# Transfers in steps, casts in smaller units and a block-diagonal W product in a recurrent layer with a memory

### Which function is being tuned?

```python
xn = layernorm(x)                                   # x: 16 x 2048 x 1024
# recurrent part: 16 heads of 64, chunks of C = 64 tokens, 32 chunks per sequence
q, k, v = xn @ Wq.T, xn @ Wk.T, xn @ Wv.T;  k = k / norm(k)
per chunk:
    attn = softmax(mask(q @ k.T / 8));  out = attn @ v + 0.1 * q @ M
    for each token t of the chunk:
        M = M - alpha * (M @ k_t) k_t.T + beta * v_t k_t.T
s = out @ Wo.T
# feed-forward part on the 512 tokens of each sequence with the highest router score:
# rmsnorm, causal attention, W_out, rmsnorm, silu(h @ W1.T) * (h @ W2.T) @ W3.T; the result replaces their rows of xn
g = silu(that)
y = x + s * g
```

### What was edited?

The transposing transfers go out one per chunk (`load_window_part`), each after a level of that chunk has been issued by PE (`behind`); in the second loop the stores and loads of the last tiles are spread over the levels too. The casts become 98 units (nearly all 128 rows of 1024 columns) in place of 42 pieces, and up to three of them per chunk are issued ahead of GpSimd's multiplications. `ka` is written as 128x128 blocks that hold the two heads' keys on the diagonal and zeros elsewhere, so that it has twice the elements, and W comes from 8 matmuls over 128 rows in place of 16 of 64x64. The counting of ranks uses one buffer `cmp_t` in place of two.

```diff
+        ka_sb = [ar.al([128, NP, 2, C], BF16) for _ in range(2)]
         kT_sb = [ar.al([128, NP, C], BF16) for _ in range(2)]
         NUL_sb = [[ar.al([128, 3, NP, C], BF16) for _ in range(2)] for _ in range(2)]
         kn_sb = U_sb = [NUL_sb[i][0][:, 1, :, :] for i in range(2)]
@@ -231,7 +232,7 @@
         prod_t = [ar.al([128, D], BF16) for _ in range(2)]
         diag_t = [ar.al([128, 128], F32) for _ in range(4)]
         sbcast = ar.al([128, T], F32)
...
@@ -359,6 +363,22 @@
             e.wait_ge(*of("xnb", r, j))
             load(e, f"xb{j % 2}", xnb_dram[r, rows(j), :], xnb_t[j % 2][:], "xnb stored", r, j)
 
+        def load_window_part(e, r, w, kt):
+
+            if kt == 0:
+                for j in range(4 * w, 4 * w + 4):
+                    e.wait_ge(*of("xnb stored", r, j))
+                if w >= 3:
+                    e.wait_ge(*of("vproj mm", r, WIN * (w - 2) - 1))
+            sig.up(f"w{w}", e.dma_start(out=xnT[w % 3][:, kt, :], in_=xnb_dram[r, cols(w), rows(kt)],
+                                        transpose=True), 16)
+            if kt == 7:
+                sig.mark(("xnT", r, w), f"w{w}")
+
+        def behind(e, r, n, li):
+
+            e.wait_ge(*of("U mm", r, n, li))
+
         def load_window(e, r, w):
             for j in range(4 * w, 4 * w + 4):
...
@@ -384,14 +404,24 @@
                                          allow_slow_non_contiguous=True), 16)
             sig.mark(("idx", r), f"ix{r}")
 
-        def load_last(e, i):
+        def load_last_s(e, i):
             r, m = last_tiles[i]
             if i >= 4:
                 e.wait_ge(*of("y", i - 4))
             e.wait_ge(*of("s stored", r, m))
+            load(e, f"es{i % 4}", se_t[i % 4][:], s_dram[r, rows(m), :], "es", i)
+
+        def load_last_g(e, i):
+            r, m = last_tiles[i]
+            if i >= 4:
+                e.wait_ge(*of("y", i - 4))
+            load(e, f"eg{i % 4}", g_t[i % 4][:], g_dram[r, rows(m), :], "eg", i)
+
+        def load_last_x(e, i):
+            r, m = last_tiles[i]
+            if i >= 4:
+                e.wait_ge(*of("y", i - 4))
             load(e, f"ex{i % 4}", xe_t[i % 4][:], x_in[r, rows(m), :], "ex", i)
-            load(e, f"es{i % 4}", se_t[i % 4][:], s_dram[r, rows(m), :], "es", i)
-            load(e, f"eg{i % 4}", g_t[i % 4][:], g_dram[r, rows(m), :], "eg", i)
 
         def store_y(e, i):
             r, m = last_tiles[i]
...
@@ -477,10 +507,11 @@
             for i in range(R):
                 load(e, "cs2", tok_sb[i][:], tok_d[i], "late consts")
             for n in range(NCH):
-                if n % WIN == 0 and n // WIN + 2 < NCH // WIN:
-                    load_window(e, 0, n // WIN + 2)
                 if n >= 4 and n % 2 == 0:
                     store_s(e, 0, (n - 4) // 2)
+                if n // WIN + 2 < NCH // WIN:
+                    behind(e, 0, n, 0)
+                    load_window_part(e, 0, n // WIN + 2, n % WIN)
                 if n == 2:
                     e.wait_ge(*of("wo"))
                     load(e, "wos", wob_dram.rearrange("(k p) o -> p k o", p=128), wo_sb[:], "wo stored")
...
@@ -517,18 +548,34 @@
             load_window(e, 1, 1)
             barrier(e, "sync", "second")
             for n in range(NCH):
-                if n % WIN == 0 and n // WIN + 2 < NCH // WIN:
-                    load_window(e, 1, n // WIN + 2)
                 if n >= 4 and n % 2 == 0:
                     store_s(e, 1, (n - 4) // 2)
+                if n + 1 < NCH:
+                    behind(e, 1, n, 0)
                 for i in range(len(last_tiles)):
-                    if load_at[i] == n:
-                        load_last(e, i)
                     if last_at[i] == n - 1:
                         store_y(e, i)
+                if n + 1 < NCH:
+                    behind(e, 1, n, 1)
+                loads = [i for i in range(2 * NT - 2) if load_at[i] == n]
+                for i in loads:
+                    load_last_s(e, i)
+                if n + 1 < NCH:
+                    behind(e, 1, n, 2)
+                for i in loads:
+                    load_last_g(e, i)
+                if n // WIN + 2 < NCH // WIN:
+                    behind(e, 1, n, 3)
+                    load_window_part(e, 1, n // WIN + 2, n % WIN)
+                if n + 1 < NCH:
+                    behind(e, 1, n, 4)
+                for i in loads:
+                    load_last_x(e, i)
             for m in (NT - 2, NT - 1):
                 store_s(e, 1, m)
-                load_last(e, 2 * NT - 2 + (m + 2 - NT))
+                load_last_s(e, 2 * NT - 2 + (m + 2 - NT))
+                load_last_g(e, 2 * NT - 2 + (m + 2 - NT))
+                load_last_x(e, 2 * NT - 2 + (m + 2 - NT))
             for i in range(2 * NT - 3, 2 * NT):
                 store_y(e, i)
             barrier(e, "sync", "end")
...
@@ -539,10 +586,17 @@
             sig.mark(label, "po")
 
         def scale_kv(e, r, n):
+            scale_k(e, r, n)
+            scale_v(e, r, n)
+
+        def scale_k(e, r, n):
             e.wait_ge(*of("kn", r, n))
             if n >= 2:
                 e.wait_ge(*of("W mm", r, n - 2))
-            po_done(e.tensor_tensor(ka_sb[n % 2][:], kn_sb[n % 2][:], over(na_sb[:]), ALU.mult), "ka", r, n)
+            po_done(e.tensor_tensor(ka_sb[n % 2][:], kn_sb[n % 2][:].unsqueeze(2).to_broadcast([128, NP, 2, C]),
+                                    nad_sb[:].unsqueeze(3).to_broadcast([128, NP, 2, C]), ALU.mult), "ka", r, n)
+
+        def scale_v(e, r, n):
             e.wait_ge(*of("v", r, n))
             if n >= 2:
                 e.wait_ge(*of("state mm", r, n - 2))
...
@@ -554,17 +608,17 @@
                 e.wait_ge(*of("attnT mm", r, n - 1))
             po_done(e.tensor_tensor(attn_sb[:], sm_sb[:], over(srec_sb[:]), ALU.mult), "attn", r, n)
 
-        def cast_weights(e, piece):
-
-            if piece < 8:
-                out, in_ = [w[rows(piece), :].rearrange("p (a o) -> a p o", a=3) for w in (wqkvb_dram, wqkvT_d)]
-            elif piece == 8:
-                out, in_ = [w.rearrange("(a p) o -> p a o", a=8) for w in (woutb_dram, woutT_d)]
-            elif piece < 9 + KFF:
-                out, in_ = [w[piece - 9].rearrange("p (a k) c -> a p (k c)", a=2) for w in (w12b_dram, w12_d)]
+        def cast_weights(e, unit):
+
+            if unit < 24:
+                out, in_ = [w[rows(unit // 3), cols2(unit % 3)] for w in (wqkvb_dram, wqkvT_d)]
+            elif unit < 32:
+                out, in_ = [w[rows(unit - 24), :] for w in (woutb_dram, woutT_d)]
+            elif unit < 32 + 2 * KFF:
+                o, a = (unit - 32) // 2, unit % 2
+                out, in_ = [w[o].rearrange("p (a k) c -> a p (k c)", a=2)[a] for w in (w12b_dram, w12_d)]
             else:
-                part = slice(256 * (piece - 9 - KFF), 256 * (piece - 8 - KFF))
-                out, in_ = [w[part, :].rearrange("(a p) o -> p a o", a=2) for w in (w3b_dram, w3T_d)]
+                out, in_ = [w[rows(unit - 32 - 2 * KFF), :] for w in (w3b_dram, w3T_d)]
             sig.up("pc", e.dma_start(out=out, in_=in_), 16)
 
         def scatter_tokens(e, r, j, last):
...
@@ -633,15 +687,24 @@
             load_weights("wk", wk_sb, wqkvT3_d[1])
             load_weights("wv", wv_sb, wqkvT3_d[2])
             load_weights("wq", wq_sb, wqkvT3_d[0])
-            pieces = 9 + KFF + DFFP // 256
+            units = 24 + 8 + 2 * KFF + KFF
             scale_kv(e, 0, 0)
             load_wo()
             for n in range(NCH):
+                casts = range(min(units, units * n // 28), min(units, units * (n + 1) // 28))
+                for unit in casts[0:1]:
+                    cast_weights(e, unit)
                 if n + 2 < NCH:
-                    scale_kv(e, 0, n + 1)
+                    scale_k(e, 0, n + 1)
+                for unit in casts[1:2]:
+                    cast_weights(e, unit)
+                if n + 2 < NCH:
+                    scale_v(e, 0, n + 1)
+                for unit in casts[2:3]:
+                    cast_weights(e, unit)
                 scale_attn(e, 0, n)
-                for piece in range(min(pieces, pieces * n // 28), min(pieces, pieces * (n + 1) // 28)):
-                    cast_weights(e, piece)
+                for unit in casts[3:]:
+                    cast_weights(e, unit)
                 if n == 28:
                     sig.mark(("casts",), "pc")
                 if 8 <= n < 12:
...
@@ -937,12 +1000,12 @@
 
             mine = sc_sb[r][:, j:j + 1]
             e.wait_ge(*of("sbcast", r, T // 512 - 1))
-            if j >= 2:
-                e.wait_ge(*of("counts", r, j - 2))
+            if j:
+                e.wait_ge(*of("counts", r, j - 1))
             elif r:
                 e.wait_ge(*of("ranks", 0))
             if j:
-                dv_done(e.tensor_scalar(cmp_t[j % 2][:, 0:128 * j], sbcast[:, 0:128 * j], mine, 0.0, ALU.is_ge, ALU.add,
...
@@ -1190,7 +1253,10 @@
             e.wait_ge(*of("sigmoid"))
```

(20 more changed lines are left out.)

### What does the profiler show before the change?

The page is one execution under the profiler, slowest core; times in us unless marked ns, Lnnn a source line. Parts: engine busy times, 40 slices in busy tenths (PEclk is TensorE's granted clock), DMA queues, the critical chain, the costliest instruction groups (busy, mean ns, idle before and its releaser), DMA issues.

```text
span 1979.0 us, 62765 instructions; the slowest of 8 cores (1931.7 to 1979.0 us)
## 1 busy us (share of the span) xinstructions
PE 1528.1 (77%) x24440; PEld 879.6 (44%) x24440; DVE 1082.2 (55%) x2005; ACT 920.3 (47%) x1893; POOL 329.5 (17%) x353
## 2 busy tenths in 40 slices
PE   1178848678998777587899586986998898999883
PEld 0145524445555544234344243432455555555551
DVE  4757737566786754466211275111476676667762
ACT  3435525456665554154321263322365555655661
POOL 0012113222222332000011000011111111111110
PEclk9999979788999988798999798998899999999997
DMA  9844593344343433361577712876334432333323
GB/s 202 198 93 63 105 89 72 86 99 95 65 66 90 73 81 98 142 211 44 192 228 207 255 44 77 273 218 183 97 120 128 120 122 99 125 120 113 105 88 107
DMA packets 189422, 246.96 MB, mean 125 GB/s; under 512 B 97488, under 2 KB 121552, under 8 KB 189008
## 3 DMA queue, kind: packets, MB, share of 16 engines
q1 hardware_dynamic: 106432, 166.68, 27.9%
q0 software_dynamic: 82704, 76.26, 19.1%
HBM read 207.55 MB, written 86.52 MB: 149 GB/s over the span
## 4 chain that ended last, share of the span: by engine, by line
PE 58%; issue 12%; DMA 12%; DVE 8%; ACT 7%; POOL 1%; another core or an unknown queue 1%; DVEq 0%; ACTq 0%; SPq 0%; POOLq 0%
PE pbW L1228 17%; PE pbW L1256 13%; PE pbW L1287 6%; PE pbW L1377 6%; DMA g_dram<-AR 5%; DMA AR<-x 4%; ACT AR L677 3%; PE pbW L1248 3%; PE pbW L1583 2%; PE pbW L1496 2%; PE pbW L1240 2%; PE pbW L1588 2%; DVE AR L1022 1%; ACT AR L827 1%; PE pbW L1337 1%
## 5 line engine op out<-in xcount | busy, mean ns | idle before, releaser
L677 ACT ACTIVATE AR<-pbW 128x512 bf16<-128x512 f32 (+1 forms) x1097 | 609.2, 604 | 595.6 <-PE pbW L1248 259.9
L1228 PE MATMUL pbW<-AR 64*64 64x64 bf16 (+1 forms) x15904 | 450.1, 204 | 128.8 <-issue 51.0
L1228 PEld LDWEIGHTS pbW<-AR 64*64 64x64 bf16 x15904 | 371.9, 111 | 258.4 <-issue 248.2
L1022 DVE TENSOR_TENSOR AR<-pbW,AR 128x512 bf16<-128x512 f32 x372 | 256.5, 690 | 294.4 <-ACT AR L677 121.3
L1256 PE MATMUL pbW<-AR 128*64 128x512 bf16 x2048 | 293.1, 409 | 9.1 <-issue 6.2
L545 POOL TENSOR_TENSOR AR<-AR,na_sb 128x512 bf16<-128x512 bf16 x62 | 64.5, 1041 | 821.3 <-DVE AR L1002 483.1
L1256 PEld LDWEIGHTS pbW<-AR 128*64 128x64 bf16 x2048 | 104.7, 114 | 95.0 <-issue 30.1
L1287 PE MATMUL pbW<-AR 128*128 128x512 bf16 x512 | 122.5, 388 | 22.6 <-DVE AR L1002 21.3
L1377 PE MATMUL pbW<-AR 128*128 128x512 bf16 x512 | 126.5, 391 | 3.8 <-ACT AR L677 3.4
L1248 PE MATMUL pbW<-id_bf,AR 128*128 128x128 bf16 x760 | 77.9, 227 | 46.1 <-issue 19.6
L1177 DVE TENSOR_TENSOR AR<-pbW,AR 128x512 bf16<-128x512 f32 x44 | 30.2, 691 | 141.4 <-ACT AR L845 85.0
(11 more groups left out here) (118 smaller groups left out, 1826.3 us busy)
## 6 DMA issues: line engine op xcount, KB each, us to landing
AR<-x SPq DMA_DIRECT2D x64, 512.0 KB, 4.9
AR<-w12b_dram SPq DMA_DIRECT2D x44, 512.0 KB, 6.5
AR<-x POOLq DMA_DIRECT2D x32, 512.0 KB, 5.8
g_dram<-AR POOLq DMA_DIRECT2D x32, 512.0 KB, 6.4
AR<-g_dram SPq DMA_DIRECT2D x32, 512.0 KB, 6.1
y<-AR SPq DMA_DIRECT2D x32, 512.0 KB, 3.3
AR<-wqkvb_dram SPq DMA_DIRECT2D x12, 1024.0 KB, 11.1
w12b_dram<-w POOLq DMA_DIRECT2D x22, 512.0 KB
```

What stands on the lines that cost most here:

```text
L677: ac_done(e.activation(out, in_, AF.Copy), *label)
L1022: dv_done(e.tensor_tensor(after, NU_B[:, :, 1, :], before, ALU.add), "U", r, n, li)
L1228: inst = e.matmul(out[half(i), hp], lhsT[half(i), hp, :], rhs[half(i), hp], start=first and hp in starts, stop=True, skip_group_check=True ...
```

### How fast was the old version?

| | |
|---|---|
| time, median of 3 runs (lowest, highest) | 1992.43 us (1985.62, 1994.01) |
| the profiled execution: its own time, span of its slowest core | 1980.58 us, 1979.0 us |
| spans of the 8 cores | 1931.7 to 1979.0 us |
| busy: PE, VectorE, ScalarE, GpSimd | 1528.1 (77%), 1082.2 (55%), 920.3 (47%), 329.5 us (17%) |
| first loop, 186 to 850 us: PE busy, granted clock, DMA share | 506.91 us, 0.88, 0.47 |
| feed forward, 850 to 1325 us | 386.61 us, 0.92, 0.54 |
| second loop, 1345 to 1930 us | 514.23 us, 0.97, 0.37 |
| `ka` on GpSimd (L545), mean of 62 | 1041 ns |
| a transposing transfer of SP (L368), from issue to landing, min, median, max of 48 | 2.5, 5.0, 12.7 us |

### What was expected?

PE was taken to set the pace in the two loops over 32 chunks, with gains only where that pace breaks. From 1992 us, gains of 17, 4 and 2 and costs of 4 and 3 gave 1976 us, range 1954 to 1998.

### What happened to the run time?

The edit saved 3.4% of the run time.

The changed kernel takes 1932.47 us (median of 4 runs, 1912.51 to 1950.06), the kernel before beside it 1989.03 us (1978.63 to 1994.01). The ratio is 0.966, with a 95% interval of 0.956 to 0.975: 57 us less, where 16 us had been forecast. Its profiled execution took 1927.29 us, with spans of 1876.0 to 1925.8 us. In some executions one die (cores 0 to 3, or 4 to 7) ran at a lower clock than the other; where that hits most executions of a kernel, the text gives the median span of one die over the executions that it spared.

The account below looks back on a forecast made before the run.

Parts of the forecast that it names:

- the sum: Whole kernel: 1992 - 17 - 4 - 2 + 4 + 3 = 1976 us.
- a lighter queue: First loop, GpSimd among its scatters: a 23.26 us break stretches one chunk by about 12 us; a third, 4 us, counted as won.
- their place among GpSimd's multiplications: First loop: casts put between GpSimd's multiplications eat the rest of its slack in 28 chunks, costing 3 us.
- PE's 19 us stall: First loop: PE's instructions held up behind eight transposes and large casts; single transposes and smaller casts remove about 17 us.
- Both stalls: First loop: PE's 19.00 us, of which about 17 us is won, and GpSimd's 23.26 us, of which 4 us is counted.
- 2 us for the burst: Second loop: the burst of transposes costs about 2 us, counted as won.
- W was forecast to cost 4 us: W product: its weight loads cost some 0.07 us more in each of 62 chunks, 4 us.
- The doubled `ka`: GpSimd's doubled multiplication takes 1.04 us more, which fits into the idle 1.54 us behind it.

### Why was the prediction wrong?

The direction was right, the size was not: forecast 1976 us (1954 to 1998), measured 1932 us. Of the sum's net gain of 16 us the first loop was to bring all, and the second none; the first brought 36 us and the second 17.5 us.

**The main cause of the gain is the casts of the first loop, and the prediction had them at next to nothing** (-4 us for a lighter queue, +3 us for their place among GpSimd's multiplications). With the old casts alone put back into the changed kernel it took 1994.7 us, against 1986.2 us for the kernel before; with the new casts alone in the kernel before, 1938.5 us. Two things in them work together. First, their form: the old pieces had a leading dimension of 3 or 2, which showed as plateaus of 0.2 or 0.1 of the 16 DMA engines, at 39 or 27 GB/s, lasting ten us and more, in 82704 packets; the new ones have 128 rows in front, run at up to 275 GB/s in short peaks and need 27504 packets. With the new units on the new schedule, but with a leading dimension of 2 and half as long runs, the time was 1987.8 us: nothing of the gain was left. Second, their spreading: in the new form but at the old places the spans of a die fell by 9 to 17 us (the time of the slowest core by nothing that can be told from scatter: with the 2 MB transfer split as well the ratio was 0.997, 0.993 to 1.002), as even units in a row behind GpSimd's multiplications by 28 us, and spread through the chunk by 52 us. What it is in the form, the few engines or the thousands of 4-byte packets, isn't separated: every run changed both.

**The burst of transposes was taken for the culprit of PE's 19 us stall.** The prediction read the stall as PE's instructions held up behind the burst and casts, and gave one transpose per chunk much of the credit, 17 us. It was right that transfers hold PE up: around the stall the DMA engines were 99% busy at 79 GB/s, and on all 8 cores PE went on 1.5 to 3.7 us after an instruction packet that had taken 3.9 to 6.1 us, where 1.0 us is the median. But with the burst kept and only the casts changed, the eight transposes were issued in 15.04 us in place of 40.73 us, there was no such stall, and the first loop took 604 us (before 653). With the burst gone, the old casts kept and W in its new form it took 682 us. So the burst stalls PE beside the old casts and not beside the new ones. The steps of SP gained nothing in the first loop: there the changed kernel (616.5 us) is no faster than with the bursts put back (612.4 us), and of two kernels with the old W the one with steps is slower, 623.7 against 604.0 us.

**"The load of the cast queue, whose bytes stay, so I count a third, 4 us".** This is the step that failed: it priced the queue by bytes. GpSimd's longest wait for nothing that the profile shows was 23.26 us before, 31.5 us with the old casts put back, 17.0 us with 158064 packets (all on core 0), and at most 0.6 us on any core with 30576 or 27504, always at 76 MB. The kernels with many packets are also those whose casts run on few engines, so which of the two makes GpSimd wait is open. The lines of the page before, 82704 packets in the software queue and 97488 of all packets under 512 B, were there to be read and weren't.

**Both stalls were priced at their own length, from core 0.** After the 19 us stall a projection of 8 matmuls took 1.92 us, at full clock 1.05 us; the granted clock of that stretch was 0.79, and 0.92 after. By the mean of the 8 cores the five chunks around both stalls lost 30 us, where the sum had 17 + 4. The 23.26 us wait itself was on core 0 alone (6.9 to 8.3 us elsewhere).

**The second loop was put at 2 us for the burst, and became 17.5 us shorter.** With SP's transfers put back it took 534 us in place of 520, so 14 us are theirs; the change spreads the three loads of each last tile (x, s and g: 512, 256 and 512 KB) over the chunk's levels and not only the transposes. The prediction saw only the burst. But these 14 us are no clear gain of the kernel, since the same steps cost time in the first loop: between two kernels that differ by the steps alone the time went from 1938.5 to 1933.0 us, and beside the old casts the steps and the new W together made it 8 us longer (1994.7 against 1986.2 us).

**W was forecast to cost 4 us, and no cost is seen.** The term took 0.058 us for a load of 128 columns from a group of four transposing products. In place the eight loads span 0.29 us, 0.036 us each, against 0.37 us for the sixteen small ones; the sum should have taken loads that stand in front of 64-column matmuls. It also had a slip: 0.46 less 0.37 us is 0.09 us and not 0.07, which makes 6 us in 62 chunks. With the W product put back the kernel took 1933.0 us in place of 1932.5, and the second loop 523.9 us in place of 520.1.

**The casts among GpSimd's multiplications were forecast to cost 3 us.** Against the same units in a row behind them they gain 24 us on the cores 0 to 3. A unit is issued in 0.54 us, half of the 1.1 us of the old pieces (with a leading dimension of 2 a unit takes 1.1 us again). The doubled `ka` takes 1.90 us and fits, as forecast. PE's longest-waiting products wait less without a releaser, 56.8 us in place of 70.6 us on core 0, which fits transfers that leave room for its instructions; that those waits are instruction loads is argued from the profile, not measured.

### What carries over to other kernels?

For transfers that run beside the work, read packets and the busy share per slice and not bytes: a share that stands at 2/16 or 3/16 with a flat rate is a transfer on 2 or 3 engines, and putting 128 rows in the leading dimension moves the same bytes and frees the rest. Then spread such transfers evenly, also within the loop body: here neither the form at the old places nor the new schedule in a bad form made the kernel faster, and both together took 48 us off. Waits "for nothing that the profile shows" on the compute engines, at a DMA share near 1 and a low rate, point to the transfers and not to the engine; the packets of the instruction queue just before the wait ends tell more. And compare the same core of two profiles only where the same die is the slow one in both.

### What was not expected of the hardware?

- The software queue, with 76 MB in all of them, took 27504, 82704 or 158064 packets by the leading dimension and run length of the casts' access pattern alone, with its share of engine time hardly changed (20.2%, 19.1%, 22.0%). The 55200 packets more of the second carried 0.21 MB, the 130560 more of the third 0.49 MB: about 4 bytes each.
- GpSimd, issuing a transfer into that queue, stood up to 31.5 us at a time on core 0 (7 waits of 2.2 to 17.0 us with 158064 packets), and its multiplications behind it with it; with 27504 or 30576 packets it never stood over 0.6 us.
- Transposes in steps beside the old casts made the first loop longer (682 us) than a burst beside them (653 us); the kernel with the steps had the new W too.
- Eight weight loads of 128x128 before matmuls of 64 columns took 0.29 us, where four before transposing matmuls took 0.23 us.
